# Four-layer convolution and attention kernel: logits in one operation, spread values loaded by columns, a shifted residual copied by GpSimd, fillers placed anew

## What was changed

The logits' layout is reordered so that a phase has three dimensions instead of four, and the factors 2, 4 and 8 go into the addition. The spread values are loaded in seven pieces of 448 columns, each waited for by its own W2 chunk; the fillers ahead of them are 10 instead of 25. One square root of a single column is put ahead of the norm of layer 1. GpSimd writes, during the filter, the residual plus the shift in column order into the tile xn, and the late layers' first sum reads that.

```diff
-SPREAD_WAIT, TURN_WAIT, REST_WAIT, ROWS_WAIT = 25, 14, 8, 3
+SPREAD_WAIT, TURN_WAIT, REST_WAIT, ROWS_WAIT = 10, 14, 8, 3
-SUMS_WAIT, COPIES_WAIT = 5, 3
+SUMS_WAIT, COPIES_WAIT = 5, 2
...
-rows = stream[q][...].rearrange("p (a q) v -> p a q v", a=2)
+rows = stream[q][...].rearrange("p (a q) v -> p q a v", a=2)
...
-return logit[:, RUNS[r][2]:RUNS[r][2] + RUNS[r][3], :, o:W:4]
+return logit[:, RUNS[r][2]:RUNS[r][2] + RUNS[r][3], :, o:W:4].rearrange("t q a v -> t (q a) v")
...
-return tile[0:2 * TAPS, 0:2 * RUNS[r][3] * QV].rearrange("t (a q v) -> t q a v", a=2, v=QV)
+return tile[0:2 * TAPS, 0:2 * RUNS[r][3] * QV].rearrange("t (n v) -> t n v", v=QV)
...
 for o in (0, 1, 2, 3):
-    terms = pair[0 if o % 2 else 1][:, at]
+    terms = as_logits(pair[0 if o % 2 else 1], r)
+    out = phase(r, o)
     if p == MINUS_TWO and o:
-        link(nc.vector.tensor_scalar_mul(terms, terms, (None, 2.0, 4.0, 4.0)[o]))
-    out = phase(r, o)
-    last = nc.vector.tensor_tensor(out, out, as_logits(pair[0 if o % 2 else 1], r), ALU.add)
+        last = combine(out, terms, 2.0 ** o, out)
+    else:
+        last = nc.vector.tensor_tensor(out, out, terms, ALU.add)
...
 for half in range(2):
-    rows = slice(C // 2 * half, C // 2 * (half + 1))
     sp.wait_ge(spread_stored[half], 16)
-    sp.dma_start(val[rows, :], s.val_dram[rows, :]).then_inc(spread_loaded, 16)
+for c in range(NCH):
+    at = slice(c * CH, (c + 1) * CH)
+    sp.dma_start(val[0:C, at], s.val_dram[:, at]).then_inc(spread_loaded[c], 16)
...
-pe.wait_ge(spread_loaded, 32)
...
+        pe.wait_ge(spread_loaded[c], 16)       # ahead of W2 chunk c
...
+nc.scalar.activation(cens[:, 1, 0:1], cens[:, 0, 0:1], ACT.Sqrt)   # ahead of layer 1's norm
...
 # back(c), layer 1's norm
+take(pe, ("normal", c))
+if c >= NCH - 2:
+    stay_warm(nc, s, ps(("normal", c)), 1)
 moved(pe, ("turned", c))
-take(pe, ("normal", c))
...
 # GpSimd, filter layer, behind its clearing of tiles
+tokens = s.x[:, :].rearrange("c (y x) -> c x y", x=W)
+columns = s.xn[0:C, :].rearrange("c (x y) -> c x y", y=H)
+for n in range(2):
+    at = slice(n * W // 2, (n + 1) * W // 2)
+    nc.gpsimd.tensor_scalar(columns[:, at, :], tokens[:, at, :], k["shift2"][:, 0:1], None,
+                            ALU.add).then_inc(shifted, 1)
...
 # leave2(n): its writes to xn wait for the last sum
+if n == 0:
+    moved(act, ("inv2", NCH - 1))
...
 # add(n)
-xcols = s.x[:, :].rearrange("c (y x) -> c x y", x=W)[:, n * NB2:(n + 1) * NB2, :]
-nc.vector.scalar_tensor_tensor(
-    out=chunk(s.x_cols, n).rearrange("c (x y) -> c x y", y=W),
-    in0=ps(("inv2", n))[0:C, 0:NB2 * W].rearrange("c (x y) -> c x y", y=W),
-    scalar=k["shift2"][:, 0:1], in1=xcols, op0=ALU.add, op1=ALU.add).then_inc(
-        emptied(("inv2", n)), 1)
+nc.vector.tensor_tensor(chunk(s.x_cols, n), ps(("inv2", n))[0:C, 0:CH], chunk(s.xn, n),
+                        ALU.add).then_inc(emptied(("inv2", n)), 1)
```

More of the change, by code:

```diff
@@ L548, in convolve @@
                         first = ((FIRST_TAP[p] + k) * NJ + j) * 2 * TAPS
-                        rows = stream[q][:, (POINTS * h + p) % RING, j:j + NPR, k:k + QV].rearrange("p (a q) v -> p a q v", a=2)
+                        rows = stream[q][:, (POINTS * h + p) % RING, j:j + NPR, k:k + QV].rearrange("p (a q) v -> p q a v", a=2)
                         last = nc.tensor.matmul(ps(key)[0:2 * TAPS, 0:2 * pairs * QV],
                                                 wconv[w][:, first:first + 2 * TAPS],
-                                                rows if pairs == QC else rows[:, :, q0:q0 + pairs, :],
+                                                rows if pairs == QC else rows[:, q0:q0 + pairs, :, :],
                                                 start=(i == 0), stop=(i == len(steps) - 1))
@@ L1012, in layer1 @@
         sim_ready, mask_ready, out_ready = sem("sim_ready"), sem("mask_ready"), sem("out_ready")
-        spread_loaded, ones_set, select_loaded = sem("spread_loaded"), sem("ones_set"), sem("select_loaded")
+        ones_set, select_loaded = sem("ones_set"), sem("select_loaded")
+        spread_loaded = [sem(f"spread_loaded{c}") for c in range(NCH)]
         spread_stored = [sem(f"spread_stored{i}") for i in range(2)]
@@ L1016, in layer1 @@
                  score_ready, cen2_ready, cen3_ready, cen_sq_ready, cen_root, blockd2_ready, xsq_ready, xsq_summed,
-                 dot_ready, sim_ready, mask_ready, out_ready, *spread_stored, spread_loaded, ones_set,
+                 dot_ready, sim_ready, mask_ready, out_ready, *spread_stored, *spread_loaded, ones_set,
                  select_loaded]
@@ L1586, in filter_layer @@
         gaps_clear, impulse = sem("gaps_clear"), sem("impulse")
-        turn_first = sem("turn_first")
+        turn_first, shifted = sem("turn_first"), sem("shifted")
         rowf_stored = [sem(f"rowf_stored{i}") for i in range(R)]
@@ L1590, in filter_layer @@
         colout_stored = [sem(f"colout_stored{i}") for i in range(R)]
-        local = [gaps_clear, impulse, turn_first, *rowf_stored, *colin_loaded, *colout_stored]
+        local = [gaps_clear, impulse, turn_first, shifted, *rowf_stored, *colin_loaded, *colout_stored]
         def load_columns(eng, n):
@@ L1628, in _ @@
                 nc.gpsimd.memset(s.x_cols_tile[:, :], 0.0).then_inc(gaps_clear, 1)
+                tokens = s.x[:, :].rearrange("c (y x) -> c x y", x=W)
[4 more added lines that the diff above has]
+                                            ALU.add).then_inc(shifted, 1)
                 pool.wait_ge(gaps_clear, R + 1)
+                pool.wait_ge(shifted, 2)
             @block.sync
```

## What the kernel has to compute

```python
# layer 0: logits of 49 taps by a 7x7 convolution of q and k, then softmax
attn = conv(concat(q * scale, k), w_dm) + b_dm + bias_table     # 3 heads x 49 x 56 x 56
x = x + w_proj @ sum(v_windows * softmax(attn)) + b_proj
# layer 1: clustering; "out" is spread back from centres to all positions
out = einsum('bmc,bmn->bnc', out, sim)
x = x + (W2 @ out + b2)
# layer 2, on tokens: a filter of two Fourier transforms, then a feed-forward net
t = layernorm(tokens(x))                  # over 96 channels
h = relu(bn1(t @ w1));  X = fft(h)        # over the 3136 tokens
y = ifft(relu(X.real * rd - X.imag * idg + rb) + 1j * relu(X.imag * rd + X.real * idg + ib)).real
t = tokens(x) + bn2(y @ w2)               # bn2's shift is shift2 in the kernel
t = t + ffn(layernorm(t))
# layer 3: linear attention and another feed-forward net
```

## The kernel as it stood

| what | value |
|---|---|
| time, median of 2 runs | 481.54 us (480.78 to 482.3) |
| profiled execution: its own time, its span | 483.4 us, 481.6 us |
| busy over the span | PE 423.8 us (88%), DVE 285.2 us (59%), ACT 185.0 us (38%), POOL 58.1 us (12%) |
| granted TensorE clock, mean of the slowest core | 0.948 |
| PE's waits for the logits (L565), stretch 60 to 150 us | 7.2 us in 2 waits |
| DVE busy, 60 to 100 us and 412 to 424 us | 34.01 of 40 us; 11.87 of 12 us |
| loads of the spread values (L1084) | 2 of 588 KB, 6.5 us from issue to landing |
| DMA share, 287 to 290 us | 0.00 |
| ACT's table load ahead of the first root of layer 1's norm (L1517) | 1.28 us, from 293.08 us |

### Profiler output for the unedited kernel

The page is one execution under the profiler, slowest core; times in us unless marked ns, Lnnn a source line. Parts: engine busy times, 40 slices in busy tenths (PEclk is TensorE's granted clock), DMA queues, the critical chain, the costliest instruction groups (busy, mean ns, idle before and its releaser), DMA issues. The chain is left out here.

```text
span 481.6 us, 7263 instructions; the slowest of 8 cores (473.1 to 481.6 us)
## 1 busy us (share of the span) xinstructions
PE 423.8 (88%) x2701; PEld 321.4 (67%) x2701; DVE 285.2 (59%) x618; ACT 185.0 (38%) x368; POOL 58.1 (12%) x69
## 2 busy tenths in 40 slices
PE   1899988985978999899998999799969998879973
PEld 1377875764778766446967776556669997668541
DVE  3697897987496575463234207454033415995896
ACT  4558307322501321135411104333212232994595
POOL 7320190000000000031400000220000000220011
PEclk9999998997997999999579799899999999999997
DMA  8600000240027274146980080034576630000002
GB/s 225 203 2 0 2 0 1 66 128 1 1 67 225 73 189 126 46 125 202 280 320 0 21 180 2 0 132 186 194 157 146 129 105 24 2 1 1 1 16 86
DMA packets 29658, 44.13 MB, mean 92 GB/s; under 512 B 5336, under 2 KB 25720, under 8 KB 29048
## 3 DMA queue, kind: packets, MB, share of 16 engines
q1 hardware_dynamic: 28600, 42.42, 31.1%
q10 hardware_dynamic: 1024, 1.25, 0.9%
HBM read 27.27 MB, written 16.39 MB: 91 GB/s over the span
## 5 line engine op out<-in xcount | busy, mean ns | idle before, releaser
L163 PE MATMUL psum<-small_consts 128*128 128x320 f32 x228 | 71.1, 460 | 11.7 <-DMA small_consts<-small_in 9.7
L550 PE MATMUL psum<-stream_high,wconv_high 128*98 128x392 f32 (+1 forms) x184 | 63.2, 343 | 6.4 <-DVE stream_low L791 6.4
L163 PEld LDWEIGHTS psum<-small_consts 128*128 128x128 f32 x228 | 43.7, 200 | 31.1 <-DMA small_consts<-small_in 9.7
L550 PE MATMUL psum<-stream_low,wconv_high 128*98 128x392 f32 (+1 forms) x184 | 61.9, 336 | 0.0
L550 PE MATMUL psum<-stream_high,wconv_low 128*98 128x392 f32 (+1 forms) x184 | 61.8, 336 | 0.0
L550 PEld LDWEIGHTS psum<-stream_high,wconv_high 128*98 128x98 f32 x184 | 32.6, 177 | 16.5 <-DVE stream_low L791 8.5
L550 PEld LDWEIGHTS psum<-stream_low,wconv_high 128*98 128x98 f32 x184 | 32.6, 177 | 3.0
L550 PEld LDWEIGHTS psum<-stream_high,wconv_low 128*98 128x98 f32 x184 | 32.4, 176 | 3.2
L1929 POOL CAST hq<-act 128x448 fp8e5<-128x448 f16 x14 | 10.1, 721 | 149.3 <-DVE act L2134 118.6
L1795 DVE SCALAR_TENSOR_TENSOR hid<-psum,attend_consts 128x384 f32<-128x384 f32 x28 | 13.6, 548 | 17.3 <-PE psum L1663 17.3
L1701 PE MATMUL psum<-colin,m 128*128 128x192 f32 x112 | 20.0, 330 | 3.7 <-DMA colin<-turn 3.7
(11 more groups left out here) (288 smaller groups left out, 837.8 us busy)
## 6 DMA issues: line engine op xcount, KB each, us to landing
turn<-rowf SPq DMA_DIRECT2D x6, 768.0 KB, 3.3
band<-image SPq DMA_DIRECT2D x20, 224.0 KB, 3.9
colin<-turn SPq DMA_DIRECT2D x12, 336.0 KB
m<-m_in SPq DMA_DIRECT2D x1, 3584.0 KB, 20.9
image<-prob SPq DMA_DIRECT2D x18, 196.0 KB
ma<-ma_in SPq DMA_DIRECT2D x1, 1624.0 KB, 24.1
band<-image SPq DMA_DIRECT2D x8, 176.0 KB, 3.9
band<-taps_in SPq DMA_DIRECT2D x1, 1372.0 KB, 12.1
```

Source lines behind the costliest of these rows:

```text
L163: nc.tensor.matmul(out[:, 0:WARM_COLS], s.k["ident"][:, :], s.small_consts[:, 0:WARM_COLS], start=True, stop=True)
L550: last = nc.tensor.matmul(ps(key)[0:2 * TAPS, 0:2 * pairs * QV], wconv[w][:, first:first + 2 * TAPS], rows if pairs == QC else rows[:, :, ...
```

## Timing with the edit

The kernel now needs 1.1% less time.

| | before | changed |
|---|---|---|
| ratio changed to before, 95% interval | | 0.989 (0.985 to 0.993) |
| profiled execution: its own time, its span | 483.4 us, 481.6 us | 478.5 us, 476.7 us |
| span of the core, median of 8 cores in the profile | 475.9 us | 471.6 us |

The changed kernel is 1.1% faster, about 5 us; 12 us were forecast. Of its 12 executions 8 took 484 to 487 us, longer than the kernel before usually takes, with a lower granted clock on one or more cores, the other four 475.5 to 478.5 us; the ratio compares the undisturbed ones of both kernels, and what the eight did in each stage was not traced.

The account below looks back on a forecast made before the run. In each of three stages the relieved engine was taken as the one the next work waits for. Terms 5 + 1 + 0.5 + 3 + 2.5 = 12 us gave 481.5 - 12 = 469.5 us, range 464.5 to 475.5.

Parts of the forecast that it names:

- with nothing for the new order: 3 us: Logits: 1 us at each of two turns, 0.6 us at the last two, the new order counted as nothing; 3 us.
- Three scalings folded into the additions: Logits: three scalings of 0.25 us each go per pair of points two, shortening turns that wait for VectorE; 3 us.
- Spread values loaded by columns with ten fillers ahead of them: End of layer 1: fillers set the first W2 product's start; first piece lands at 284.5 to 285 us; worth 5 us.
- The root's table loaded ahead: Norm of layer 1: the early square root takes a 1.28 us table load off the first chunk's chain; 1 us at most.
- a filler less: Norm of layer 1: one filler fewer behind the first chunk's chain; 0.5 us.
- Late sums: Late layers: seven sums of 1.03 us become plain additions of about 0.62 us, VectorE busy nearly all the time; 2.5 us.
- Filter, nothing: Filter: no change forecast, 0 us for the first pass and 0 us for the second.
- one way in which all could be given back: Behind 10 fillers TensorE idles 3 us, clock halves for W2 and norm; GpSimd's copies hold up VectorE in filter; 483 us.
- The other half of that way: Filter: GpSimd's two long strided copies hold up VectorE, part of the way to 483 us.

## Afterwards

### Why the prediction missed by more than half

The main cause: the change reorders the convolution's moving operand, so that TensorE alternates between the two halves of the rows, and each 392-column product then starts 0.209 us after the one before and not 0.189 us. Put alone into the kernel before, this order made layer 0 (from the convolution's first product to layer 1) 4.0 us longer, 176.5 against 172.5 us, and the kernel 1.1% slower; a part of this stands in two later stages at the lower clock. With the old read order and the new order made by the write into PSUM, and 15 fillers instead of 10 ahead of W2, the kernel took 472.9 us, against 476.5 us for the changed kernel with 15 fillers. The prediction said of the logits' part "with nothing for the new order: 3 us". That is the step that failed. A price of nothing is right for VectorE (the addition of 392 columns took 0.88 us with either layout), but not for the engine that reads the streams in this order, and TensorE is the busiest engine of this stage: in the stretch of 20 to 60 us of the kernel before it is busy for 39.01 of 40 us, VectorE for 33.57 us.

Of 12 us forecast about 5 us were measured. By stages the 7 us between are 4.6 us in layer 0 (3 us shorter was forecast, 1.6 us longer was measured), 2.0 us in the filter and 1.4 us in the late layers, less 0.5 us each that the spread stage and the W2 and norm stage brought beyond their forecasts.

The other steps, one by one:

- Three scalings folded into the additions, 3 us: right. With the old read order kept and the new order made on the write side, layer 0 took 169.6 us, 2.9 us less than before. On top of the new read order the factor brought 2.4 us (176.5 to 174.1 us), so that the two together made layer 0 1.6 us longer.
- Spread values loaded by columns with ten fillers ahead of them, 5 us: right for the start of the W2 products, which came 5.5 us sooner after the spread products (12.2 instead of 17.7 us). The old fillers did outlast the loads. What the wait behind the ten fillers can cost in the stage after it is the last point of this list.
- The root's table loaded ahead, 1 us, and a filler less, 0.5 us: the sum is near the measured 2.0 us (from the first W2 product to the filter's first product 20.2 us before, 18.2 us changed), but that is luck. At the full clock this stage took 18.8 us before, on three cores, so only 0.6 us is there to be explained by the two steps. The table load brought almost nothing: TensorE's first wait of the norm's end comes 13.9 us into the stage before and 13.8 us in the changed kernel. The other 1.5 us are the clock: five of before's eight cores had the lower level for 3.4 us at the end of this stage, around TensorE waits of 0.77 and 1.01 us. The change also puts one filler ahead of each of the last two groups of transposes, which the prediction did not count; the waits there are 0.21 and 0.45 us, and none of the changed kernel's cores had the lower level. It was so on 13 of the 16 cores of the two kernels with 25 fillers ahead of W2 and without these two, and on none of the 24 of the three kernels with them whose stage began at the full clock. No run added them alone.
- Late sums, 2.5 us: mis-sized. Each sum fell from 1.03 to 0.61 us, but the stage only by 1.1 us (45.2 to 44.2 us). In the kernel before ScalarE had no idle time from 16 to 28 us of this stage of 45 us, behind the seventh sum, and the same holds for the changed kernel. ScalarE's groups of three operations that write the tile `sum`, one group for each chunk, start 3.0 to 3.3 us apart in both; the changed kernel's first group starts 0.87 us sooner in the stage and its last 1.05 us sooner, so that almost all of the gain is there after the first chunks and the later sums add little. That ScalarE's pace is the reason is read from the traces; no run changed it. Two rows show it (windows of its core 1; columns: stretch, length, busy time of PE, PEld, DVE, ACT, POOL, granted clock, DMA share, GB/s):

```profile
416.00:420.00 4.00, 3.44 (x29) 2.67 (x26) 3.93 (x12) 4.00 (x11) 0.89 (x1) 1.00 0.00 2
420.00:424.00 4.00, 3.21 (x21) 2.07 (x21) 3.97 (x14) 4.00 (x11) 0.66 (x1) 1.00 0.00 0
```

- Filter, nothing: wrong by 2.0 us, 1.4 of it in the first pass. GpSimd's copies are not the cause of these 1.4 us. They ran beside VectorE for 11.5 us, and its operations there kept their 548 ns; and the kernel before with only the seven loads and the ten fillers, which has no such copy, shows the same first pass (39.6 us). What differs is when one 16 KB transfer on the queue of instructions comes. In the changed kernel it starts, on core 7, in the middle of the last store to DRAM, and the store's last packets trickle behind it. The DMA view of that stretch, 332 to 335.5 us, in 40 slices:

```profile
DMA  9959997998999440020002000000000000000000
GB/s 492 421 211 527 386 421 316 609 386 351 421 386 386 176 141 0 0 35 0 0 0 35 0 0 0 35 35 0 35 35 35 0 35 35 0 0 0 0 0 0
...
q8 instruction: 1, 0.02, 1.6%
```

and of the same store in the kernel before, 336.5 to 339.5 us, with no transfer on that queue:

```profile
DMA  2993597989999999979898999999989220000000
GB/s 82 410 737 164 205 410 287 492 328 410 451 369 410 451 369 492 369 287 533 328 451 328 451 410 369 451 369 369 451 328 410 82 82 0 0 0 0 0 0 0
```

  From the last store's issue to the loads that wait for it pass 2.6 to 3.3 us before and 4.3 to 4.6 us in the changed kernel, on all eight cores. In the four kernels with ten fillers the transfer starts 32.3 to 33.2 us after the filter's first product on each of the 32 cores; in the four with 15 or 25 it starts at 27.4 to 29.2 us, ahead of the last store, and the first pass takes 38.0 to 38.6 us by the median of the cores, up to 39.9 us on single cores with 15. With 15 fillers and the copies it is 0.5 us longer than with 25 and no copies, and the last store's wait is 2.8 to 4.0 us; why is open. That the number of TensorE instructions ahead moves the transfer fits all eight traces; no run moved it by itself. The second pass's 0.6 us is not explained either: the changed kernel with 15 fillers, the same there, took 51.3 us and not 52.0 us.

- The prediction named one way in which all could be given back: TensorE has 3 us without work behind the ten fillers, and the clock falls to half there. It gave a kernel slower by over 2% a chance of 0.02. The mechanism is real, and it was luck that the changed kernel's profile escaped it. Three kernels with the same ten fillers had their W2 and norm stage at the lower clock in part and took 26.2 to 28.4 us for it. All three were slower than before: with the logits' part undone by a ratio of 1.006, with the new order moved to the write 1.004, and with the seven loads and ten fillers alone 1.015. In the profile of the changed kernel the fillers ran in part at 1.2 GHz, took 7.34 us, and left a wait of 0.68 us; where they ran at 2.4 GHz they took 5.65 us and left 2.40 us. With 15 fillers the stage took 18.1 to 18.3 us on all cores, in the changed kernel and in the one that writes PSUM in the new order. The other half of that way, GpSimd's copies holding VectorE up in the filter, did not occur.

On the products' distance: by the Trainium skill, "TensorE: Matmul & The Clock Gate", section "Back-to-back issue gap", the gap of an isolated product of N columns at the full clock is N / 2.4 + 2.5 ns, which makes an estimate of 166 ns for 392 columns. The traces, where products with their weight loads follow each other, have 189 ns in the old order and 209 ns in the new one; the measurement decides here.

### What to carry to other kernels

When a layout is changed for one engine's sake, price it on every engine that reads or writes in it, the busiest first, and compare the distance between starts of back-to-back products, not their durations. If the consumer wants another order, let the matmul's write to PSUM make it: here that was free, where the same order on the read side cost 20 ns for each product. Fillers have to reach to the moment at which the data is there: here a gap of 2.0 to 2.6 us behind them cost 8 to 10 us in the next stage, through the clock, and it did not show in the changed kernel's own profile.

### What the runs showed of the hardware

- The moving operand's order has a price on TensorE: 392 columns in 28 runs of 14 elements took 0.189 us with the runs in rising order and 0.209 us with the runs alternating between two halves, and 196 columns 0.098 and 0.107 us, about 0.7 ns for each run in both. Why was not tested.
- The same alternation on the write side, 14 elements in a row in PSUM, left 0.189 us as it was, and 0.098 us for 196 columns. By the Trainium skill, "Advanced Engine Details and Errata", section "PSUM Cachelines", a pattern that is not contiguous slows matmuls significantly; with runs of 14 elements this trace does not show it.
- A wait of 2.0 to 2.6 us of TensorE, behind 5.65 us of fillers at the full clock, was followed by 13 us or more at 1.2 GHz within the next stage on all 24 cores, although TensorE had work nearly all that time (on one core it was busy for 26.25 of the 28 us behind the wait). Waits of 0.52 to 1.01 us, behind 7.15 to 7.34 us of fillers that ran in part at 1.2 GHz, were not, on any of eight cores.
- One 16 KB transfer on the queue of instructions, in the middle of a store spread over all DMA engines, went with a last store that landed about 1.6 us later (4.3 to 4.6 us after its issue instead of 2.6 to 3.3 us); it was not moved by itself.
